# One-layer vision transformer, one core: the values products and two output projections placed earlier in the attention's pair sequence

### What is the reference?

```python
h = _layernorm(x)
q, k, v = jnp.split(h @ w_qkv, 3, axis=-1)              # 12 heads of 64
dots = einsum('bhid,bhjd->bhij', q, k) * scale[None, :, None, None]
se = dots.mean(axis=1, keepdims=True)                   # mean over the heads
dots = where(diag, -inf, dots)
keep = the top 27 of the 36 in each row
attn = softmax(where(keep, dots, -inf) + se)
out = einsum('bhij,bhjd->bhid', attn, v)                # heads side by side: 768
x = x + out @ w_out + b_out
```

### What was edited?

From turn 5 on, turn s makes the values of pair s instead of pair s-1; turn 4 makes those of pairs 3 and 4. The values get two more buffers, which lie in the part of `region_experts` where the first weights of experts will be loaded, so that load waits for the last attention product too. ScalarE copies the values of pairs 5 to 7 out between `pT_out` and the exponential of the turn, and its loop over turns is written out. Output projection 0 runs at the end of turn 5 in bank 2, and ScalarE copies it into a buffer of its own, from which VectorE later adds it; projection 1 runs behind the sequence, in bank 3, between the transposes and the attention product of pair 5. Projection 2 stands behind the transposes of pair 6, as before.

```diff
--- before.py
+++ after.py
@@ -50,6 +50,7 @@
 PROJ_BANK = (4, 5, 6, 1, 4)
 HN_BANK = (7, 0, 7, 5, 6)
 XN_BANK = (2, 3, 2, 3, 6)
+OUT_BANK = (2, 3, 4, 5, 4)
 
 
 def hidden_bank(s):
@@ -227,6 +228,9 @@
         sums = take2(HEADS, "p (h n) -> p h n", h=HEADS)
         inv = take2(HEADS, "p (h n) -> p h n", h=HEADS)
         pblk = [sb(f"pblk{i}", [P, HEADS, PT]) for i in range(2)]
+        first_out = work[:, 6600:6600 + D]
+        for i in (6, 7):
+            vv.append(region_experts[:, i * INNER:(i + 1) * INNER].rearrange("p (h d) -> p h d", h=HEADS))
 
 
         assert at <= 5000
@@ -310,6 +314,7 @@
             "qk_mm", "v_mm", "s_mm", "pT_mm", "av_mm"))
         qk_ev, v_ev, d_ev, t_ev, o_ev = (sem(n) for n in (
             "qk_ev", "v_ev", "dots_ev", "pT_ev", "oT_ev"))
+        first_out_ev = sem("first_out_ev")
         top8, dropped, se_sum, se_done, logit, rmax, shifted, expd, summed, invd, probs = (sem(n) for n in (
             "top8", "dropped", "se_sum", "se_done", "logits_ready", "row_max", "shifted", "exp_done",
             "row_sum", "row_inv", "probs_ready"))
@@ -379,6 +384,7 @@
             sp.dma_start(w2s[:, 0:COMMON], w2[:, 1:EXP]).then_inc(w2_in, 16)
 
             sp.wait_ge(v_mm, PAIRS)
+            sp.wait_ge(av_mm, PAIRS)
             sp.dma_start(w1a[0:DH, 0:COMMON], w1[0:DH, 1:EXP]).then_inc(w1_in, 16)
 
 
@@ -520,7 +526,7 @@
                 for m in range(HP):
                     for odd in range(2):
                         mm = nc.tensor.matmul(ps[64 * odd:64 * odd + 64, 6, m * PT:(m + 1) * PT],
-                                              vv[s % 2][0:PT, 2 * m + odd, :], pT[0:PT, odd * HP + m, :, :],
+                                              vv[s % 4][0:PT, 2 * m + odd, :], pT[0:PT, odd * HP + m, :, :],
                                               start=True, stop=True)
                 mm.then_inc(av_mm, 1)
 
@@ -564,19 +570,11 @@
             pe.wait_ge(qk_ev, 4 * HP)
             dots(2)
             values(1)
-            for s in range(3, PAIRS):
-                dots(s)
-                probs_T(s - 3)
-                values(s - 1)
-                av(s - 3)
-
-
-            pe.wait_ge(wo_in, 16)
-
             def out_proj(t):
                 pe.wait_ge(o_ev, min(PAIRS, (t * P + rows(t) + PT - 1) // PT))
-                wait(pe, h2_done, t - 1)
-                bank = 4 + t % 2
+                if t == TT - 1:
+                    pe.wait_ge(h2_done, TT - 2)
+                bank = OUT_BANK[t]
                 for m in range(HP):
                     parts, o = column_tiles(t, m)
                     mm = nc.tensor.matmul(ps[o:o + rows(t), bank, 0:D], oT[:, m, t * P:t * P + rows(t)],
@@ -590,13 +588,25 @@
                                           xnT[:, k, t * P:t * P + rows(t)], ws_s[:, k, :],
                                           start=(k == 0), stop=(k == 1))
                 mm.then_inc(lg_mm, 1)
+            for s in range(3, PAIRS):
+                dots(s)
+                probs_T(s - 3)
+                if s == 6:
+                    pe.wait_ge(first_out_ev, 1)
+                values(s if s > 4 else s - 1)
+                av(s - 3)
+                if s == 4:
+                    values(s)
+                if s == 5:
+                    pe.wait_ge(wo_in, 16)
+                    pe.wait_ge(v_ev, 6)
+                    out_proj(0)
+            probs_T(PAIRS - 3)
+            pe.wait_ge(v_ev, PAIRS)
+            out_proj(1)
+            av(PAIRS - 3)
+            probs_T(PAIRS - 2)
             pe.wait_ge(d_ev, PAIRS)
-            out_proj(0)
-            probs_T(PAIRS - 3)
-            values(PAIRS - 1)
-            av(PAIRS - 3)
-            out_proj(1)
-            probs_T(PAIRS - 2)
             out_proj(2)
             av(PAIRS - 2)
             probs_T(PAIRS - 1)
@@ -951,13 +961,16 @@
             def residual(t):
 
                 n = rows(t)
-                dve.wait_ge(om_mm, t + 1)
-                ins = nc.vector.tensor_tensor(out=h[0:n, t, :], in0=ps[0:n, 4 + t % 2, 0:D], in1=h[0:n, t, :],
+                if t:
+                    dve.wait_ge(om_mm, t + 1)
+                else:
+                    dve.wait_ge(first_out_ev, 1)
+                ins = nc.vector.tensor_tensor(out=h[0:n, t, :], in0=(ps[0:n, OUT_BANK[t], 0:D] if t else first_out), in1=h[0:n, t, :],
                                               op=ALU.add)
                 if t == TT - 1:
                     ins.then_inc(last_half, 1)
                     dve.wait_ge(last_half, 1)
-                    ins = nc.vector.tensor_tensor(out=h[0:64, t, :], in0=ps[64:P, 4 + t % 2, 0:D],
+                    ins = nc.vector.tensor_tensor(out=h[0:64, t, :], in0=ps[64:P, OUT_BANK[t], 0:D],
                                                   in1=h[0:64, t, :], op=ALU.add)
                 ins.then_inc(h2_done, 1)
             dve.wait_ge(h_out_b, 2)
@@ -1224,10 +1237,10 @@
                                              ps[:, (2, 3, 0, 1)[n % 4], 0:288], ACT.Copy,
                                              scale=(nscq[:, m:m + 1], 1.0)[which]).then_inc(qk_ev, 1)
 
-            def v_out(s, par):
+            def v_out(s):
                 act.wait_ge(v_mm, s + 1)
-                wait(act, av_mm, s - 1)
-                nc.scalar.activation(vv[par][0:PT].rearrange("p (c h) d -> p c (h d)", c=2), ps[0:PT, 2:4, 0:384],
+                wait(act, av_mm, s - 3)
+                nc.scalar.activation(vv[s % 4][0:PT].rearrange("p (c h) d -> p c (h d)", c=2), ps[0:PT, 2:4, 0:384],
                                      ACT.Copy).then_inc(v_ev, 1)
 
             def pT_out(s):
@@ -1252,15 +1265,23 @@
                 nc.scalar.activation(ee[par], rr[par], ACT.Exp).then_inc(expd, 1)
 
             exps(0, 0)
-            v_out(0, 0)
-            v_out(1, 1)
+            for s in range(2):
+                v_out(s)
 
             def pair(s, par):
 
                 pT_out(s - 3)
+                if 5 <= s < PAIRS:
+                    v_out(s)
                 exps(s - 2, par)
                 o_out(s - 3)
-                v_out(s - 1, 1 - par)
+                if s <= 4:
+                    v_out(s - 1)
+                if s == 4:
+                    v_out(s)
+                if s == 5:
+                    act.wait_ge(om_mm, 1)
+                    nc.scalar.activation(first_out, ps[:, OUT_BANK[0], 0:D], ACT.Copy).then_inc(first_out_ev, 1)
             def common_high_out(k):
 
                 act.wait_ge(common_up_in, 32)
@@ -1271,9 +1292,8 @@
             common_high_out(0)
             pair(4, 0)
             common_high_out(1)
-            with act.Fori(2, PAIRS // 2) as i:
-                for par in range(2):
-                    pair(2 * i + 1 + par, 1 - par)
+            for s in range(5, PAIRS + 1):
+                pair(s, s % 2)
             exps(PAIRS - 1, 1)
             for s in (PAIRS - 2, PAIRS - 1):
                 pT_out(s)
```

### What did one profiled run look like?

One profiled execution on the slowest core, in us unless ns is written; L12 is line 12 of the kernel. 1 busy time (PEld: TensorE's weight loads), 2 busy tenths in 40 slices (PEclk: granted clock), 3 DMA queues, 4 the chain that ended last, 5 costly groups with the idle time before them and its releaser, 6 DMA issues.

```text
span 211.8 us, 4704 instructions
## 1 busy us (share of the span) xinstructions
PE 169.6 (80%) x1707; PEld 130.1 (61%) x1707; DVE 144.3 (68%) x579; ACT 67.3 (32%) x126; POOL 70.1 (33%) x76
## 2 busy tenths in 40 slices
PE   0017663998899978877799988988999999999970
PEld 0012323997699957666588977886865555566660
DVE  0569997546675999999988778687425466555340
ACT  0007816000465534565343461561003111011100
POOL 4000940042100266565753222008400344443341
PEclk9999675799999999999889999999999999999998
DMA  5999995000699994000002970001172311110120
GB/s 136 245 241 266 286 402 217 0 2 0 198 288 230 293 428 179 2 3 3 3 3 65 223 161 0 2 3 38 48 186 56 75 42 46 49 40 19 37 59 19
DMA packets 8331, 24.31 MB, mean 115 GB/s; under 512 B 3010, under 2 KB 5773, under 8 KB 7861
## 3 DMA queue, kind: packets, MB, share of 16 engines
q1 hardware_dynamic: 7318, 22.00, 36.3%
q0 software_dynamic: 992, 2.02, 3.5%
HBM read 21.10 MB, written 2.91 MB: 113 GB/s over the span
## 4 chain that ended last, share of the span: by engine, by line
PE 50%; DVE 32%; DMA 6%; issue 5%; DVEq 1%; ACT 1%; POOL 1%; SPq 1%; POOLq 1%
PE ps L689 10%; PE ps L712 7%; DVE region_tokenizer L801 6%; PE ps L468 6%; DVE work L917 6%; DMA region_tokenizer<-xk_dram 5%; PE ps L582 4%; PE ps L499 4%; PE ps L739 4%; DVE work L906 3%; PE ps L512 3%; PE ps L701 3%; DVE work L903 2%; PE ps L531 2%; PE ps L522 2%
## 5 line engine op out<-in xcount | busy, mean ns | idle before, releaser
L689 PE MATMUL ps<-region_experts,work 96*64 (+1 forms) x64 | 22.4, 492 | 0.2
L691 PE MATMUL ps<-second_up_w,work 96*64 96x384 f32 (+1 forms) x64 | 22.4, 492 | 0.0
L1297 ACT ACTIVATE work<-ps 128x768 f32<-128x768 f32 x8 | 6.5, 810 | 47.2 <-PE ps L691 47.2
L468 PE MATMUL ps<-region_tokenizer 120*128 120x192 f32 (+1 forms) x80 | 15.4, 366 | 4.9 <-DVE region_tokenizer L801 4.9
L512 PE MATMUL ps<-cst,pblk 128*72 128x128 f32 x96 | 13.0, 290 | 6.3 <-POOL pblk L1358 6.3
L712 PE MATMUL ps<-region_experts,work 128*64 x96 | 17.0, 329 | 0.5 <-DVE work L1125 0.5
L468 PEld LDWEIGHTS ps<-region_tokenizer 120*128 120x128 f32 (+1 forms) x80 | 13.7, 205 | 6.0 <-issue 5.8
L714 PE MATMUL ps<-second_down_w,work 128*64 128x192 f32 x96 | 17.1, 329 | 0.0
L1397 POOL DMA_INDIRECT work<-acc_scratch,row_i x8 | 10.8, 1344 | 16.0 <-DMA out_dram<-work 13.8
L917 DVE MATCH_REPLACE8 work<-work 128x36 f32<-128x36 f32 x96 | 15.9, 177 | 0.0
L1405 POOL DMA_INDIRECT out_dram<-work,row_i x8 | 7.9, 990 | 22.7 <-DVE work L1134 20.2
(11 more groups left out here) (175 smaller groups left out, 450.1 us busy)
## 6 DMA issues: line engine op xcount, KB each, us to landing
region_experts<-w_dram SPq DMA_DIRECT2D x2, 2304.0 KB
region_experts<-w_dram SPq DMA_DIRECT2D x1, 4608.0 KB, 29.4
region_tokenizer<-pk_dram SPq DMA_DIRECT2D x5, 576.0 KB, 15.6
wq_s<-wqkv_dram SPq DMA_DIRECT2D x1, 2304.0 KB, 19.2
region_tokenizer<-xk_dram SPq DMA_DIRECT2D x4, 540.0 KB, 7.6
xg_scratch<-work SPq DMA_DIRECT2D x2, 388.0 KB
region_experts<-w1c_dram SPq DMA_DIRECT2D x2, 384.0 KB, 4.6
work<-xg_scratch SPq DMA_DIRECT2D x8, 96.0 KB, 2.1
```

The source lines that it names most:

```text
L468: mm = nc.tensor.matmul(ps[o:o + rows(t), PROJ_BANK[t], 0:D], xc[0:ROWS, s, t * P:t * P + rows(t)], weff[0:ROWS, s, :], start=(s < parts), ...
L689: nc.tensor.matmul(ps[0:GS, c, 0:384], xT[par][0:n, k, 0:GS], w[0:n, bass.ds(e, 1), cols], start=(k == 0), stop=(k == 1))
L691: mm = nc.tensor.matmul(ps[GS:P, c, 0:384], xT[par][0:n, k, GS:P], wb1[par][0:n, k, cols], start=(k == 0), stop=(k == 1))
```

### What were the times without the change?

| what | us |
|---|---|
| median of three executions | 214.03 (212.9 to 214.21) |
| the profiled execution | 213.62 |
| its span in the trace | 211.8 |
| TensorE matmul busy | 169.6 (80%) |
| VectorE busy | 144.3 (68%) |
| ScalarE busy | 67.3 (32%) |
| GpSimd busy | 70.1 (33%) |

### Did it help?

New time over old: 1.0385, so slower.

The kernel after takes 221.94 us (median of four executions, 221.02 to 222.66) against 213.89 us before (four executions, 212.9 to 214.21): a ratio of 1.0385 (95% interval 1.0354 to 1.0416), 8.05 us slower. Timed a second time, beside the last experiment, it took 221.42 us (218.46 to 222.45, six executions) against 213.83 us, a ratio of 1.0300 (1.0245 to 1.0356). Ratios go by the fast executions alone: of the six of the second timing the three of 221.96 to 222.45 us, more than 1.5% above the fastest, are left out, so the 1.0300 stands for 220.08 us, the mean of the other three, while the medians given are those of all executions. Slower was forecast, but by 3.75 us; both medians lie above the range.

The account below looks back on a forecast made before the run. VectorE was taken to set the time in the pair sequence. Losses of 1.4 + 1.8 + 1.4 + 1.4 = 6.0 us less 2.25 us given back made it 3.75 us slower: 217.8 us, range 215.3 to 220.5.

Parts of the forecast that it names:

- The cause of the loss: ScalarE, turns 5 to 7: the exponential waits for the values product and its 0.80 us eviction, about 1.4 us too late.
- the second values product of turn 4: TensorE, turns 4 and 5: it makes the transposes of turn 5 begin near 93.7 instead of 91.89, 1.8 us more.
- The waits: VectorE, turns 5 to 7: 1.4 + 1.8 us lost in turn 5, 1.4 in each of turns 6 and 7, 6.0 us.
- the order on ScalarE: Turns 5 to 7: with the eviction first, the circle takes about 7.5 us where VectorE needs 6.1, 1.4 us lost per turn.
- First step that failed: End of the pair sequence: shedding TensorE's backlog (output projection 0, the last values) gives back 2.25 us.
- Second step that failed: TensorE on the circle: transposes and values taken as 3.2 us, with no term for a lower clock.

Follow-up runs that it names:

- the last experiment: The kernel after with spare matmuls in both long TensorE waits, 14 in turn 7 and 17 behind the sequence: 218.87 us, ratio 1.0254.

### Why the direction was right and the size wrong

**The cause of the loss, as forecast.** The kernel became slower because, in turns 5 to 7, ScalarE's copy of the values was put ahead of the exponential. ScalarE takes both from one stream, so the exponential then waits for the whole values product and its copy, VectorE's row sum waits for the exponential, and GpSimd's next probabilities wait for the row sum. Putting the exponential back ahead of the copy, with nothing else changed, took the kernel from 3.0 to 3.9% slower down to 0.7% slower (215.64 us against 213.63 before). With the second values product of turn 4 cut short as well, the kernel was level with the one before (213.97 us, ratio 1.0023, 0.9987 to 1.0059), though the later weight load, the written-out loop and the earlier projections stayed: these cost nothing that shows. The Trainium skill, "Trainium Architecture — The Big Picture", section "Inside one NeuronCore", says that each engine has its own instruction stream and that the streams meet only through semaphores; the trace agrees: the copy's wait of 1.32 us for the values product held up, until 98.34 us, an exponential whose input did not depend on it and was written by 93.90.

**The waits, as sized.** The prediction summed three waits of VectorE, 3.2 us in turn 5 and 1.4 in each of turns 6 and 7. An execution without a fall of the clock in turn 7 showed 3.24 + 1.40 + 1.43 us. Of the wait in turn 5, 1.57 us came of the second values product of turn 4: with nine of its ten matmuls left out the wait was 1.64 instead of 3.21 us, and the other two turns kept theirs. The prediction had 1.8 us for this term and 1.4 for the order on ScalarE.

**First step that failed: what the end gives back.** The prediction took the 2.25 us between VectorE's last probabilities and TensorE's last transposes as backlog that the shed work (projection 0, the last values) would take away. What came back was 0.98 us. The timeline of VectorE before, the row sums of turns 4 and 7 and the next one:

```profile
82.83 0.59 DVE L927 TENSOR_REDUCE work<-work 128x12 f32<-128x432 f32 x1
...
107.59 0.60 DVE L927 TENSOR_REDUCE work<-work 128x12 f32<-128x432 f32 x1 [0.30 <-ACT work L1252]
...
114.27 0.60 DVE L927 TENSOR_REDUCE work<-work 128x12 f32<-128x432 f32 x1 [0.49 <-ACT work L1252]
```

The same row sums, and from the timeline of TensorE the last transposes, in an execution of the kernel after with the clock at 1.00 in turn 7:

```profile
82.50 0.59 DVE L937 TENSOR_REDUCE work<-work 128x12 f32<-128x432 f32 x1
...
113.16 0.60 DVE L937 TENSOR_REDUCE work<-work 128x12 f32<-128x432 f32 x1 [1.43 <-ACT work L1265]
...
119.24 0.59 DVE L937 TENSOR_REDUCE work<-work 128x12 f32<-128x432 f32 x1
```

```profile
126.80 1.50 PE L518 MATMUL ps<-cst,pblk 128*72 128x128 f32 x12
```

From the row sum of turn 4 to that of turn 7 the kernel before took 24.76 us and the kernel after 30.66, 5.90 us more. From there to the last transposes, which began at 122.21 before, it was 14.62 and 13.64 us: 0.98 us less, where 2.25 had been counted on. A reader could have seen why in the trace of the kernel before: GpSimd wrote the probabilities of pair 6 by 117.49, and TensorE took them up at 117.95.

```profile
115.35 2.14 POOL L1358 TENSOR_TENSOR pblk<-work 64x432 f32<-64x432 f32 x2 [3.36 <-issue]
```

```profile
117.95 1.47 PE L512 MATMUL ps<-cst,pblk 128*72 128x128 f32 x12
```

These two fences are the timelines of GpSimd and of TensorE before. So TensorE was only 0.46 us behind there, and of that 0.38 us came back (from the row sum ahead of it to the last transposes 7.94 us before, 7.56 after). From these transposes to the last ones it had projection 2 and the attention product of pair 6 to do, which the change leaves in place: 122.21 - 117.95 = 4.26 us before, and after, from the same two timelines, 129.20 - 124.91 = 4.29 us.

```profile
122.71 2.15 POOL L1378 TENSOR_TENSOR pblk<-work 64x432 f32<-64x432 f32 x2 [2.79 <-issue]
```

```profile
124.91 1.50 PE L518 MATMUL ps<-cst,pblk 128*72 128x128 f32 x12 [0.30 <-POOL pblk L1378]
```

The other 0.60 us came back one pair earlier: from the row sum of turn 7 to the next it was 6.68 us before and 6.08 after. Before, the transposes of pair 5, which lie between them, stood behind projection 0 and behind a stretch of lower clock, and the next row sum waited 0.49 us; how the 0.60 us divide between these two is not shown.

With the exponential ahead of the copy again and the second product cut short, when hardly a wait was left in the turns, it was 121.81 - 108.16 = 13.65 us, 0.97 us less than before. That is the size of the give-back. In the profiled execution it was lost again outside this stretch: the row sum of turn 4 came 0.55 us later (83.38), and the part behind the start of the last transposes took 89.9 us instead of 89.6. Among the traces these two stretches vary from 82.50 to 83.76 us and from 89.6 to 89.9 us.

**Second step that failed: TensorE's clock was left out.** The longer circle makes TensorE wait 2.89 us for GpSimd in turn 7, and in the profiled execution it came out of that wait at a granted clock of 0.50: transposes of 2.78 us instead of 1.50, and a wait of 2.84 us for VectorE instead of about 1.4. With 14 spare matmuls in that wait the clock stayed at 1.00 and the wait was 1.40 us. The Trainium skill, "TensorE: Matmul & The Clock Gate", section "What's actually happening", says that the throttled clock is the default and activity releases it; the filled runs agree: in both traces with this wait filled the clock was 1.00 behind it, while with the same wait unfilled it fell in two traces of three (in one of them the second product was cut short).

How much of the time hangs on this is less sure. With both long waits filled the kernel took 218.87 us (218.67 to 219.84), 5.04 us above the kernel before; unfilled, beside it, 221.42 us (218.46 to 222.45). The medians are 2.55 us apart, the means behind the two ratios 0.99 us, with intervals that overlap. Over all timings, the ten executions with the wait of turn 7 filled took 218.16 to 219.84 us, and nine of the ten unfilled ones 220.88 to 222.66; the tenth, 218.46 us, is the one whose trace shows no fall in turn 7. Against the first profiled execution (221.02 us) it is 2.56 us shorter. Of these, 1.41 us lie between the row sums of turns 6 and 7 (9.03 and 7.62 us), the clock's part, and 0.98 us ahead of the row sum of turn 4 (83.48 and 82.50), where the change does nothing yet. So 1.4 us are shown to be the clock's, in an execution in which it falls. Filling the second wait as well gave no more (218.81 us with one wait filled, 218.87 with both, timed on two occasions).

The kernel before had such a fall too, in turn 7. Its transposes from the timeline of TensorE, and a view of the stretch that they begin (granted clock 0.70 on average):

```profile
104.12 2.54 PE L512 MATMUL ps<-cst,pblk 128*72 128x128 f32 x12 [1.40 <-POOL pblk L1358]
```

```profile
104.12:109.80 5.68, 5.68 (x46) 4.60 (x46) 5.15 (x36) 1.67 (x4) 3.07 (x4) 0.70 0.00 0
```

There TensorE had a reserve, and the fall made VectorE wait only 0.30 us (the row sum at 107.59). In the kernel after the same engine stands on the circle, and the delay reaches VectorE. The prediction gave the clock no term.

**The sum.** The spans of the first two profiled executions, 211.8 and 219.1 us, differ by 7.3 us. Between the row sum of turn 4 and that of turn 7 the kernel after took 7.31 us more, against 6.0 forecast; the 1.31 us beyond that are about the clock's 1.41 in turn 7. From there to the last transposes it took 0.97 us less, against 2.25 forecast. That makes 6.34 us instead of 3.75; the remaining 0.96 us lie outside, 0.65 ahead of the row sum of turn 4 and 0.31 behind the start of the last transposes. Without the fall it is 5.90 - 0.98 = 4.92 us, close to what the filled kernel shows (5.04).

What stays open: the executions above 221.02 us have no trace, so where they lost up to 1.6 us more is not shown. One candidate is a longer fall behind the sequence. With only the wait of turn 7 filled, the transposes there took 2.78 us, and it was 14.31 us from the row sum of turn 7 to the last transposes, against 13.64 and 13.65 in the two traces of the unfilled kernel, where they took 1.98 and 2.09. The distance of the first measurement (8.05 us) from the second (7.59) is open too.

### What carries over to other kernels?

When a copy moves forward in an engine's stream, ask what stands behind it there and what the copy itself waits for: a copy that waits for a product of its own turn holds up everything behind it, and if the next turn's input hangs on that, the price is paid in every turn. Before counting a backlog at the end as a gain, look for the latest point at which the engine still waits for someone else, or nearly does; of the backlog, expect back what lies behind that point, as far as the change removes it, and what the chain ahead of it gains. And where a change makes TensorE wait in a stage that had been dense, put the lower clock behind that wait into the range.

### What did the hardware show beyond expectation?

The same kernel with the same idle time of 2.89 us ahead of the same transposes ran them at a granted clock of 0.50 in one execution (2.78 us) and of 1.00 in another (1.50 us). In the kernel before, a wait of 1.40 us was followed by transposes of 1.50 us in turns 5 and 6 and of 2.54 us in turn 7. So in these traces the length of the wait alone does not tell whether the clock falls, and a kernel whose chain runs through such a wait can differ from one execution to the next, here by 1.4 us. Spare matmuls in the wait of turn 7 ended 0.29 us before the probabilities came, so they delayed nothing, and the ten executions that had them lie within 1.7 us (218.16 to 219.84), against 4.2 us (218.46 to 222.66) for the ten without.
